# Last gathers read 2 KB rows of two parts of the state, summed by two float32r products a step

## The edit

`attend_close` now also splits each window's new state in two: VectorE keeps the upper 20 bits of each float (a bitwise and with -4096), GpSimd subtracts that from the state, and SyncE stores both side by side in a second table, `x3_pairs`, as rows of 512 floats (2 KB). `last_gathers` fetches these rows instead of those of `x3_rows`; its ring has the same 16 slots, each twice as wide. A step's product becomes two products with the same one-hot tile, one for each half, with operands of type float32r instead of float32, added in the same bank. The buffers `rows`, `state` and `gates` of the gate parts move to the staging buffer to make room, and `bias_hh` to the room of the weights.

```diff
@@ -5,6 +5,7 @@
 
 F32 = mybir.dt.float32
 BF16 = mybir.dt.bfloat16
+F32R = mybir.dt.float32r
 I32 = mybir.dt.int32
 ALU = mybir.AluOpType
 ACT = mybir.ActivationFunctionType
@@ -35,6 +36,7 @@
 PAD_DST = 1 << 20
 BIG = 1e30
 LOW = -1e37
+HIGH_BITS = -4096
 PLACES = 4
 BANKS = 4
 BANK = 512
@@ -88,6 +90,12 @@
         if len(shape) == 4:
             part = part.rearrange("p (a b c) -> p a b c", a=shape[1], b=shape[2])
         return part
+
+
+def one_pass(nc, k, name, part):
+
+    at = k.big_at + 4 * (part.offset - k.big[:, :].offset)
+    return nc.alloc_sbuf_tensor_at(name, [P, part.shape[1]], F32R, offset=at)[:, :]
 
 
 def psum(nc, ctx, name, shape, dt=F32):
@@ -1789,14 +1797,16 @@
         z = sets.take([P, S, D])
         b_sum = sets.take([P, D])
         part = sets.take([P, S, D])
+        pair = sets.take([P, S, 2 * D])
         sps = [psum(nc, ctx, f"ac_s{i}", [P, 512]) for i in range(2)]
         pps = [psum(nc, ctx, f"ac_p{i}", [P, 512]) for i in range(2)]
         x = k.X.rearrange("p w d -> p (w d)")
         s_w, s_first, s_root1, s_two, s_stats, s_mom2, s_root2, s_inv2, s_shift2, s_new, s_sent = sems(
             nc, k, *(f"ac_{n}" for n in ("w", "first", "root1", "two", "stats", "mom2", "root2", "inv2", "shift2", "new",
                                          "sent")))
-        s_count, s_index, s_bturn, s_bturned, s_proj, s_term, s_fetched = sems(
-            nc, k, *(f"nt_{n}" for n in ("count", "index", "turn", "turned", "proj", "term", "fetched")))
+        s_count, s_index, s_bturn, s_bturned, s_proj, s_term, s_fetched, s_high, s_low = sems(
+            nc, k, *(f"nt_{n}" for n in ("count", "index", "turn", "turned", "proj", "term", "fetched", "high", "low")))
+        s_pair = sems(nc, k, *(f"nt_pair{n}" for n in range(S)))
         block = ctx.enter_context(nc.Block())
         over = lambda engine, *stages: over_windows(engine, *stages, slots=S)
 
@@ -1811,8 +1821,14 @@
                 sp.wait_ge(s_new, w + 1)
                 sp.dma_start(k.x3_rows[bass.ds(w * P, P), :], x[:, node_window(w)]).then_inc(s_sent, 16)
 
-            over(sp, (send, 6))
+            def send_pair(w, slot, nodes):
+                sp.wait_ge(s_low, w + 1)
+                sp.dma_start(k.x3_pairs[bass.ds(w * P, P), :], pair[:, slot, :]).then_inc(s_pair[slot], 16)
+
+            over(sp, (send, 6), (send_pair, 6))
             sp.wait_ge(s_sent, 16 * NW)
+            for n in range(S):
+                sp.wait_ge(s_pair[n], 16 * len(range(n, NW, S)))
 
         @block.gpsimd
         def _(pool):
@@ -1831,7 +1847,13 @@
                 pool.wait_ge(k.s_z[slot], turns(w, slot, 1) + 16)
                 pool.tensor_tensor(here, here, k.acc[:, sum_window(w)], ALU.add).then_inc(s_fetched, 1)
 
-            over(pool, (fetch, 0), (add_fetched, 1))
+            def split_low(w, slot, nodes):
+
+                pool.wait_ge(s_high, w + 1)
+                pool.tensor_tensor(pair[:, slot, D:], x[:, node_window(w)], pair[:, slot, 0:D],
+                                   ALU.subtract).then_inc(s_low, 1)
+
+            over(pool, (fetch, 0), (add_fetched, 1), (split_low, 6))
 
         @block.tensor
         def _(pe):
@@ -1935,8 +1957,16 @@
                 dve.scalar_tensor_tensor(out=shift2[:, slot:slot + 1], in0=moments2[:, slot, 0:1], scalar=-1.0,
                                          in1=scale2[:, slot:slot + 1], op0=ALU.mult, op1=ALU.mult).then_inc(s_shift2, 1)
 
+            def split_high(w, slot, nodes):
+
+                dve.wait_ge(s_new, w + 1)
+                if not early(w, S):
+                    dve.wait_ge(s_pair[slot], turns(w, slot, 1))
+                dve.tensor_scalar(pair[:, slot, 0:D].bitcast(I32), x[:, node_window(w)].bitcast(I32), HIGH_BITS, None,
+                                  ALU.bitwise_and).then_inc(s_high, 1)
+
             over(dve, (count, 0), (second_inverse, 4), (add_terms, 3), (second_shift, 4), (measure, 3),
-                 (second_moments, 3))
+                 (second_moments, 3), (split_high, 5))
 
 
 
@@ -1947,7 +1977,7 @@
 def gate_weights(k):
 
     w = Kit()
-    room = Arena(k.sims)
+    room = w.room = Arena(k.sims)
     w.hidden = room.take([P, 2, H3])
     w.ways = room.take([P, 4, H3])
     w.ways_bias = room.take([P, 2, H3])
@@ -2029,12 +2059,13 @@
 def gate_parts(nc, k, ctx, room):
 
     w = k.gate
-    rows = room.take([P, D])
-    state = room.take([P, 2, D])
+    spare_room = Arena(k.staging.rearrange("p n r d -> p (n r d)"))
+    rows = spare_room.take([P, D])
+    state = spare_room.take([P, 2, D])
+    gates = spare_room.take([P, 4 * D])
     turned = room.take([P, 4 * P])
-    gates = room.take([P, 4 * D])
     bias = room.take([P, 4 * D])
-    bias_hh = room.take([P, 2 * D])
+    bias_hh = w.room.take([P, 2 * D])
     tps = psum(nc, ctx, "gp_t", [P, 512])
     gps = [psum(nc, ctx, f"gp_g{i}", [P, 512]) for i in range(2)]
     s_b, s_bias, s_rows, s_turn, s_turned, s_mm, s_gate, s_out = sems(
@@ -2141,9 +2172,10 @@
 
     with ExitStack() as ctx:
         room = Arena(k.side)
-        ring = room.take([P, U, D])
-        flat = ring.rearrange("p u d -> p (u d)")
-        onehot = room.take([P, HALF, P])
+        pairs = one_pass(nc, k, "l3_pairs", room.take([P, U * 2 * D]))
+        ring = pairs.bitcast(F32).rearrange("p (u d) -> p u d", u=U)
+        flat = pairs
+        onehot = one_pass(nc, k, "l3_onehot", room.take([P, HALF * P])).rearrange("p (u e) -> p u e", u=HALF)
         lasts_row = room.take([1, NC], I32)
         zeros = room.take([1, BANK])
         sums = psum(nc, ctx, "l3_sums", [P, BANKS * BANK])
@@ -2169,7 +2201,7 @@
                         pool.wait_ge(s_used, n + QUAD - U)
                     else:
                         pool.wait_ge(s_sum, STEPS + (n - NC) + QUAD - U + 1)
-                pool.indirect_dma_start(ring[:, u, :], None, k.x3_rows, bass.IndirectOffsetOnAxis(
+                pool.indirect_dma_start(ring[:, u, :], None, k.x3_pairs, bass.IndirectOffsetOnAxis(
                     ap=column, axis=0)).then_inc(s_row[u], 16)
 
         @block.sync
@@ -2208,11 +2240,14 @@
                     pe.wait_ge(s_row[u], row0 + NC + 16 * ((t - STEPS) // U + 1))
                 else:
                     chunk_ready(pe, t, node[u], s_here)
-                at = u * D if turn else slot_of(t, node[u], D)
+                at = u * 2 * D if turn else slot_of(t, node[u], 2 * D)
                 if t % QUAD == 0:
                     pe.wait_ge(s_hot, t + QUAD)
                 pe.wait_ge(s_free, (node[u] & NODE_BITS) + turn * NW)
-                pe.matmul(sums[:, bank_of(node[u] + turn, D)], onehot[:, u % HALF, :], flat[:, bass.ds(at, D)],
+                bank = sums[:, bank_of(node[u] + turn, D)]
+                pe.matmul(bank, onehot[:, u % HALF, :], flat[:, bass.ds(at, D)],
+                          start=False, stop=True, skip_group_check=True)
+                pe.matmul(bank, onehot[:, u % HALF, :], flat[:, bass.ds(at + D, D)],
                           start=False, stop=True, skip_group_check=True).then_inc(s_sum, 1)
                 push(pe, k, spare[:, 0:1])
                 fold_beside(t)
@@ -2426,6 +2461,7 @@
         k.place_row = dram("place_row", [ROWS * P], BF16).ap()
         k.kv_rows = dram("kv_rows", [NPAD, 2 * D]).ap()
         k.x3_rows = dram("x3_rows", [NPAD, D]).ap()
+        k.x3_pairs = dram("x3_pairs", [NPAD, 2 * D]).ap()
         k.node_gates = dram("node_gates", [NPAD, D]).ap()
         k.gate_rows = dram("gate_rows", [NPAD, 4 * D]).ap()
         k.v_edge = dram("v_edge", [STEPS * P, D]).ap()
@@ -2434,7 +2470,9 @@
         k.edge_rows, k.src_rows, k.src_cols = a["edges"], a["src_p"], a["src_c"]
         k.xs = sbuf(nc, ctx, "xs", [P, NW, D])
         k.X = k.xs[:, :, :]
+        k.big_at = -(-nc.sbuf_base // 32) * 32
         k.big = sbuf(nc, ctx, "big", [P, NW * AW + NW * D])
+        assert k.big_at + 4 * k.big.shape[1] == nc.sbuf_base
         k.acc = k.big[:, 0:NW * AW]
         k.side = k.big[:, NW * AW:NW * AW + NW * D]
         k.sims = sbuf(nc, ctx, "sims", [P, STEPS * HEADS])[:, :]
```

## What the kernel has to compute

```python
def _srgnn_conv(x, W, b, src, dst, num_nodes):
    xl = x @ W.T + b
    msgs = xl[src]
    agg = jax.ops.segment_sum(msgs, dst, num_segments=num_nodes)
    cnt = jax.ops.segment_sum(jnp.ones((src.shape[0],), x.dtype), dst, num_segments=num_nodes)
    return agg / jnp.maximum(cnt, 1.0)[:, None]
...
input_in = _srgnn_conv(hidden, W_in, b_in, src, dst, n)
input_out = _srgnn_conv(hidden, W_out, b_out, dst, src, n)
inputs = jnp.concatenate([input_in, input_out], axis=-1)
gi = inputs @ W_ih.T + b_ih
gh = hidden @ W_hh.T + b_hh
...
return (1.0 - input_gate) * hidden + input_gate * new_gate
```

## Baseline

| what | value |
|---|---|
| time, median of 3 runs | 6590.19 us (6589.9 to 6593.78) |
| profiled execution, span of the core | 7499.8 us, mean granted TensorE clock 0.742 |
| gathers of the first pass of `last_gathers`, first and last start | 4750.5 to 6001.0 us |
| gathers of the second pass, first and last start | 6002.3 to 7286.1 us |
| 5600 to 6100 us: PE / DVE / POOL busy | 428.02 / 75.54 / 330.35 us, clock 0.59, DMA share 0.32 |
| 6250 to 6750 us: PE / DVE / POOL busy | 415.09 / 157.94 / 346.67 us, clock 0.85, DMA share 0.40 |

### One profiled run, no edit

The page is one execution under the profiler, slowest core; times in us unless marked ns, Lnnn a source line. Parts: engine busy times, 40 slices in busy tenths (PEclk is TensorE's granted clock), DMA queues, the critical chain, the costliest instruction groups (busy, mean ns, idle before and its releaser), DMA issues. The chain is left out here.

```text
span 7499.8 us, 81478 instructions
## 1 busy us (share of the span) xinstructions
PE 5346.5 (71%) x17709; PEld 3051.3 (41%) x17709; DVE 3152.0 (42%) x6909; ACT 577.2 (8%) x1543; POOL 4784.2 (64%) x4827
## 2 busy tenths in 40 slices
PE   5666777668556565536566688788888888888887
PEld 2333333454222222224444477333333344444443
DVE  2122444458555555584444588311111123333317
ACT  0000000243000000010000002200000000000004
POOL 5666656667566666676777534666666666666665
PEclk8776766889776667667777799765555588888869
DMA  4444433433788888846666676333332333333346
GB/s 136 129 134 128 126 116 124 130 97 112 239 257 253 255 253 254 258 133 195 212 214 213 208 211 180 119 91 88 87 87 87 88 117 119 118 118 118 117 101 192
DMA packets 693302, 1164.31 MB, mean 155 GB/s; under 512 B 104143, under 2 KB 490427, under 8 KB 692756
## 3 DMA queue, kind: packets, MB, share of 16 engines
q0 software_dynamic: 224288, 633.55, 28.9%
q1 hardware_dynamic: 468486, 525.34, 21.8%
q10 hardware_dynamic: 110, 0.23, 0.0%
HBM read 870.96 MB, written 287.77 MB: 155 GB/s over the span
## 5 line engine op out<-in xcount | busy, mean ns | idle before, releaser
L2215 PE MATMUL l_sums<-big 128*128 (+1 forms) x3520 | 1692.0, 574 | 389.1 <-DVE big L195 148.4
L195 DVE TENSOR_TENSOR big<-iota_row,dst_tab 128x512 f32<-128x512 f32 x660 | 458.8, 695 | 2294.8 <-PE l_sums L2215 691.6
L1281 POOL DMA_INDIRECT bin_rows<-staging,place_tab x832 | 980.3, 1178 | 380.7 <-issue 249.2
L1167 POOL DMA_INDIRECT big<-kv_rows,idx_tab x880 | 834.3, 948 | 536.0 <-issue 245.1
L578 POOL DMA_INDIRECT big<-in_x,big x832 | 826.8, 994 | 499.9 <-SPq L148 247.5
L2172 POOL DMA_INDIRECT big<-x_rows,place_tab x880 | 887.1, 1008 | 398.0 <-issue 241.6
L2172 POOL DMA_INDIRECT big<-x_rows,idx_tab x832 | 820.4, 986 | 439.4 <-issue 242.8
L1221 PE MATMUL es_q<-big 128*128 x1760 | 723.2, 539 | 477.8 <-issue 388.8
L2215 PEld LDWEIGHTS l_sums<-big 128*128 128x128 f32 x3520 | 762.4, 258 | 544.1 <-issue 515.1
L612 PE MATMUL l_sums<-big 128*128 x1760 | 724.1, 545 | 335.4 <-issue 244.3
L1505 PE MATMUL ws_sums<-big 128*128 128x264 f32 x1760 | 555.2, 478 | 338.6 <-DVE big L1525 172.1
(11 more groups left out here) (298 smaller groups left out, 5205.5 us busy)
## 6 DMA issues: line engine op xcount, KB each, us to landing
v_edge<-big SPq DMA_DIRECT2D x880, 128.0 KB
big<-v_edge SPq DMA_DIRECT2D x220, 512.0 KB
bin_rows<-big SPq DMA_DIRECT2D x110, 520.0 KB
sims<-bin_rows SPq DMA_DIRECT2D x110, 520.0 KB
staging<-in_edges SPq DMA_DIRECT2D x104, 520.0 KB
gate_rows<-big SPq DMA_DIRECT2D x49, 512.0 KB
big<-gate_rows SPq DMA_DIRECT2D x49, 512.0 KB
big<-kv_rows,idx_tab POOLq DMA_INDIRECT x880
```

What stands on the lines that cost most here:

```text
L195: return dve.tensor_tensor(out, rows, columns.unsqueeze(2).to_broadcast([P, QUAD, P]), ALU.is_equal)
L1167: pool.indirect_dma_start(ring[:, u, :], None, k.kv_rows, bass.IndirectOffsetOnAxis(ap=k.idx[:, s:s + 1], axis=0)).then_inc(s_row[u], 16)
L1281: pool.indirect_dma_start(k.bin_rows, bass.IndirectOffsetOnAxis(ap=k.place[:, c:c + 1], axis=0), k.staging[:, g % 2, j, :], None).then_inc ...
L2215: pe.matmul(sums[:, bank_of(node[u] + turn, D)], onehot[:, u % HALF, :], flat[:, bass.ds(at, D)], start=False, stop=True, skip_group_check ...
```

## A guess before measuring

The prediction took TensorE, without slack against GpSimd, to bound the last gathers, with GpSimd's issue the limit afterwards. 6590 - 220 + 20 = 6390 us, leaning to 6375, 8 times in 10 between 6260 and 6520.

## Timing with the edit

The kernel now needs 0.75% more time.

The kernel became slower: 6636.27 us (median of 4 runs, 6630.53 to 6652.92) against 6590.05 us, a ratio of 1.0075 with a 95% interval of 1.0063 to 1.0087, or 46 us. The forecast was 6375 us.

What follows compares the result with a forecast made beforehand.

Steps and rivals of the forecast that it cites:

- GpSimd loses 353 us in the two gather passes waiting for TensorE: Both passes of the last gathers: gathers alone need 2192 of 2545 us; GpSimd stands still the remaining 353 us behind TensorE.
- relief would give back 250 (220 in the timed run): Last gathers: 353 us less about 100 for longer landings leaves 250 us of the profile, 220 at the ratio 6590/7500.
- the doubled products would be cheap: Last gathers: a float32r product costs no more than one of today's two 574 ns instructions, likely half, giving TensorE slack.
- The clock that I thought might come back: TensorE: some of its clock may also come back; no size was given.
- 2 KB rows do not slow GpSimd's issue: Last gathers: rows of 2 KB issue no slower, since those of kv_rows took 948 ns.
- The rival that I priced at 6716 us: Last gathers: doubled traffic sets the pace, 1712 gathers at 1.557 us take 2666 us; slower by over 0.2% had 0.09.
- the 100 us: Second pass: more traffic lengthens existing waits for landings of the gate parts' stores, so about 100 of 353 us is given back.
- closing the third layer would cost 20 us: Third layer's closing: a bitwise and, a subtraction and a 256 KB store per window, part hidden; 49 x 0.4 us is 20 us.

## Afterwards

### Why the prediction was wrong

**The step that failed: that GpSimd loses 353 us in the two gather passes waiting for TensorE, of which relief would give back 250 (220 in the timed run).** In a profile as long as the timed runs that wait is not there. I had read it from a profile whose span was 7499.8 us while the timed runs took 6590 us, and I scaled the gain by that ratio, as if every part had been stretched alike. It had not: instructions had their usual lengths and the surplus was waiting. A second profile of the kernel before, with a span of 6589.8 us, shows gathers 0.30 us apart, and waits for TensorE and the relay of 0.3 to 0.5 us, 30 us in all. The direct test was one float32r product a step on the old 1 KB rows: TensorE's busy time in the first pass fell from 996 to 609 us, and the kernel took 6594.62 us against 6594.27, a ratio of 1.0002 (0.9992 to 1.0011). Taking work off TensorE wins nothing, because GpSimd issues a gather every 0.946 + 0.30 us either way. Where the waits of the longer profile came from stays open.

**That the doubled products would be cheap held.** I had put one float32r product at no more than one of the two instructions of a float32 product, 0.57 us. The two took 0.57 and 0.37 us on average; TensorE's busy time in the first pass fell from 996 to 780 us. It was work off the limiting path. The clock that I thought might come back went the other way, from 0.61 to 0.52 in that pass, after TensorE became less busy, and cost nothing either.

**That 2 KB rows do not slow GpSimd's issue held.** The median gather is 946 ns with both row lengths. The traffic rose from 108 to 208 GB/s in the first pass, and the landing (from the start of a gather until its rows are there) from 2.8 to 3.7 us, without GpSimd waiting for it. The rival that I priced at 6716 us, doubled traffic setting the pace, did not happen. Its 1.557 us a gather came from the same long profile; in the second profile the stage with those rows took 1.267. Nor did the 100 us happen that I held back for longer landings in the second pass, which grew by 2 us.

**That closing the third layer would cost 20 us was low by the traces, and within the interval of the timed runs.** The split and the second store alone, with the old gathers, cost a ratio of 1.0036 (1.0021 to 1.0050), 24 us (14 to 33). In the trace of the change the fetches of that stage spread over 123.1 us instead of 95.3, and about 5 us more pass before the first gather, 32 us in all. I had allowed 0.4 us a window and it is 0.58: GpSimd's work per window grew from 1.70 to 2.40 us, and VectorE's by an instruction of 0.3 to 0.6 us.

**Left out entirely: that the comparisons hold up the gathers.** A gather that begins while VectorE compares waits for the comparison and ends 0.82 us after it. This cost 11 us of the first pass before the change and 28 after; with one of the two products left out it cost 50, and the kernel took 6660.68 us. Six idle instructions ahead of each comparison of that pass, with the change otherwise as it is, brought it back to 11 us and the time from 6636.27 to 6622.04 us. The Trainium skill, on the page "SBUF — State Buffer", section "Who interferes with whom", says that a VectorE instruction with two SBUF inputs contends with a GpSimd instruction that reads SBUF, and that the order of issue decides which of the two blocks. The comparison has two such inputs and the gather reads its indices from SBUF, and the traces agree: every long gather of the first pass of the change began behind a VectorE instruction, one that began together with a comparison took 0.95 us, and none of 276 gathers that began behind an addition with only one input in SBUF took longer than usual.

**The main cause of the 46 us** is that the change relieved an engine that was not the limit and paid for it on the one that was. In the profiled spans (6638.6 - 6589.8 = 49 us), 27.8 us are the longer closing of the third layer (`attend_close`), 4.5 us the gap after it, 17.3 us the first pass, whose gathers were held up by comparisons, and 2.2 us the second pass; the other stages gave back 3 us. That the wide rows move the comparisons to a worse moment is shown: with one product a step and 1 KB rows the gathers of the first pass were held up for 7.6 us in all, with one product and 2 KB rows for 49.8. How they do it is argued: where TensorE waits for rows to land, its products, and the comparison behind every fourth, keep a fixed distance from the gathers, and that distance grew as the landing went from 2.8 to 3.7 us.

### What to carry to other kernels

Before a gain is read from a profile, compare its span with the timed runs, and profile once more if it is longer; here a surplus of 14% could not be scaled away, because it sat in waits. Two engines that look level should be told apart by the gap between instructions of each: where GpSimd's gathers followed each other at a constant 0.30 us, relief of TensorE paid nothing. Splitting rows for such a relief has its own price: a subtraction of 0.69 us on GpSimd and a bitwise and on VectorE lengthened each window by 0.58 us. Where indirect gathers on GpSimd set the pace, keep VectorE instructions with two SBUF inputs from running when a gather begins.

### What was not expected of the hardware

- A gather of the first pass held up by a comparison ended 0.82 us after the comparison's end (median 0.819 us in each of seven profiles, all cases within 0.813 to 0.834; 0.822 in the long profile before). That is as if it ran its first 0.946 - 0.819 = 0.13 us, stopped, and went on when VectorE was done.
- What seems to count is where VectorE's inputs lie. Of gathers that began over 0.05 us after the start of an instruction of 0.69 us and over 0.18 us before its end, all were held up behind the comparison with two SBUF inputs (1348), and none behind the addition with one input in PSUM (276). The two also differ in their arithmetic, which no run separates.
- On that account less work made the kernel slower: dropping one product of the change moved it from 6636 to 6661 us, while with 1 KB rows a single product cost nothing (6594.62 against 6594.27 us).
- The doubling of the gathered bytes cost GpSimd no waiting: 208 GB/s in the first pass and 231 in the second, at DMA shares of 0.72 and 0.78, and its idle time between gathers was the same to within 3 us. Its price was the hold-ups of the first pass, probably by way of the later landing.
